# First conv transposes inside the last filter heads, gate logits from moving split rows, and eight early shared products

## What was changed

- The conv transposes of group 0 move from head 31 into head 30, and those of group 1 into head 31; they use the banks that the previous head left. VectorE adds group 0, takes its statistics and moments ahead of the product of head 30, and adds group 1 ahead of the product of head 31.
- The float32 copy of x2T is dropped. ScalarE writes the upper part only, and VectorE subtracts it, tile by tile, directly from the bank.
- The logits: the gate is split into upper and lower part, side by side in 16 columns of weights, and the rows of x2Th and x2Tl move over them (8 matmuls of 512 columns for a group). The 16 x 512 result is copied, and four small matmuls with a folding matrix bring it back to one row for each token.
- The order of the work on each engine around this changes, GpSimd's expert loads start later, and eight instead of six tiles' shared products are computed ahead of the routed experts.

```diff
-        EARLY = 6
+        EARLY = 8
-                return bank(3)
-            return bank(FRONT_USES.index((kind, pos)) % 3)
+            if kind == "conv" and pos < 2 * GT:
+                return bank((4 + pos) % 8)
+            return bank(FRONT_BANKS[FRONT_USES.index((kind, pos)) % 4])
...
+            nc.gpsimd.tensor_tensor(gate2[:, :, E_N:2 * E_N], gate[:, :, :], gateh[:, :, 0:E_N].bitcast(F32),
+                                    ALU.subtract).then_inc(sw13l_ready, 1)
...
             root2(0)
+            add_filter(FH - 2, 0)
             add_filter(FH - 1, 1)
             root2(1)
-            pool.wait_ge(filtered, FH)
-            pool.wait_ge(prod_ready, FH)
+            pool.wait_ge(xs_zeroed, 16)
+            root2(2)
+            scatter(0, 0)
+            pool.wait_ge(sh_b_ready, 2)
             load_experts(w13, w13_t, W13_EARLY, E_N, w13_in)
             load_experts(w2, w2_t, 0, E_N, w2_in)
-            pool.wait_ge(xs_zeroed, 16)
-            scatter(0, 0)
             scatter(0, 1)
-            root2(2)
...
-                nc.scalar.activation(x2T[g % 2][:, :, cols], src, ACT.Copy).then_inc(x2T_copied, 1)
-                nc.scalar.activation(x2Th[g % 2][:, :, cols], src, ACT.Copy).then_inc(x2Th_copied, 1)
+                nc.scalar.activation(x2Th[g][:, :, i * P:(i + 1) * P], src, ACT.Copy).then_inc(x2Th_copied, 1)
+            def logT_copy(g):
...
+                nc.scalar.activation(logT[g][:, :], front_bank("scores", g)[0:2 * E_N, :],
+                                     ACT.Copy).then_inc(logT_copied, 1)
...
-                    nc.vector.tensor_tensor(x2Tl[g % 2][:, :, cols], x2T[g % 2][:, :, cols],
-                                            x2Th[g % 2][:, :, cols].bitcast(F32), ALU.subtract).then_inc(x2Tl_ready, 1)
+                nc.vector.tensor_tensor(x2Tl[g][:, :, cols], front_bank("x2", pos).rearrange("p (c n) -> p c n", c=C),
+                                        x2Th[g][:, :, cols].bitcast(F32), ALU.subtract).then_inc(x2Tl_ready, 1)
...
             for i in range(GT):
-                residual2(0, i)
+                add2(0, i)
+            for i in range(GT):
+                stats2(0, i)
             moments2(0)
-            multiply_filter(FH - 1, (FH - 1) % 2)
+            multiply_filter(FH - 2, 0)
             shift2(0)
-            sum_filter(FH - 1, (FH - 1) % 2)
-            residual2(1, 0)
-            residual2(1, 1)
-            lower_x2T(0)
-            choose(0)
-            residual2(1, 2)
-            residual2(1, 3)
+            sum_filter(FH - 2, 0)
+            for i in range(GT):
+                add2(1, i)
+            multiply_filter(FH - 1, 1)
+            for i in range(GT):
+                lower_x2T(0, i)
+            sum_filter(FH - 1, 1)
+            for i in range(GT):
+                stats2(1, i)
             moments2(1)
             shared_hidden(0, 0)
             shift2(1)
-            place(0)
+            lower_x2T(1, 0)
+            lower_x2T(1, 1)
             residual2(2, 0)
             residual2(2, 1)
-            lower_x2T(1)
+            lower_x2T(1, 2)
+            lower_x2T(1, 3)
...
+            choose(0)
+            shared_hidden(0, 1)
             residual2(2, 2)
-            shared_hidden(0, 1)
             residual2(2, 3)
             moments2(2)
+            place(0)
+            shift2(2)
             choose(1)
-            shift2(2)
...
+            def gate_scores(g):
+
+                pe.wait_ge(x2Tl_ready, g * GT + GT)
+                front_free("scores", g)
+                for n, (weights, moving) in enumerate(((gate2, x2Th), (gateh, x2Tl))):
                     for c in range(C):
-                        col = (g * GT + i) * E_N
-                        last = nc.tensor.matmul(bank(LOGITS)[:, col:col + E_N], x2T[g % 2][:, c, i * P:(i + 1) * P],
-                                                gate[:, c, :], start=c == 0, stop=c == C - 1)
...
+                        last = nc.tensor.matmul(front_bank("scores", g)[0:2 * E_N, :], weights[:, c, :], moving[g][:, c, :],
+                                                start=n == 0 and c == 0, stop=n == 1 and c == C - 1)
+                last.then_inc(logT_ready, 1)
+
+            def gate_logits(g):
+
+                pe.wait_ge(logT_copied, g + 1)
+                front_free("logits", g)
+                for i in range(GT):
+                    last = nc.tensor.matmul(front_bank("logits", g)[:, i * E_N:(i + 1) * E_N],
+                                            logT[g][:, i * P:(i + 1) * P], fold[:, :], start=True, stop=True)
+                last.then_inc(logits_ready, 1)
...
-            def first_tiles():
-                pe.wait_ge(prod_ready, FH - 1)
+            def first_tiles(g):
+                pe.wait_ge(prod_ready, FH - 2 + g)
                 pe.wait_ge(conv_ready, FH // 2)
                 for i in range(GT):
-                    transpose_conv(i)
+                    transpose_conv(g * GT + i)
...
                 shared_up(g, 1, (0, 1), (1,))
                 if x2 < TILES:
+                    gate_scores(g + 1)
+                shared_up(g, 1, (2,))
+                if x2 < TILES:
                     gate_logits(g + 1)
-                shared_up(g, 1, (2,))
...
-                if 3 <= pos < TILES - EARLY - 1:
-                    shared_down(pos + EARLY + 1)
+                if 5 <= pos < TILES - 7:
+                    shared_down(pos + 7)
```

More of the change, by code:

```diff
@@ L50, in tiles_of @@
     return [(kind, g * GT + i) for i in places]
[L54 to L57, removed]
+FRONT_USES = tiles_of("x2", 0, 0, 1, 2, 3)
+FRONT_USES += [("scores", 0)] + tiles_of("x2", 1, 0, 1) + [("logits", 0)] + tiles_of("conv", 2, 0, 1)
+FRONT_USES += tiles_of("x2", 1, 2, 3) + [("scores", 1)] + tiles_of("conv", 2, 2, 3) + [("logits", 1)]
 FRONT_USES += tiles_of("conv", 3, 0, 1, 2) + tiles_of("x2", 2, 0, 1) + tiles_of("conv", 3, 3) + tiles_of("x2", 2, 2, 3)
-FRONT_USES += tiles_of("x2", 3, 0, 1, 2, 3)
+FRONT_USES += [("scores", 2), ("logits", 2)]
+FRONT_USES += tiles_of("x2", 3, 0, 1, 2, 3) + [("scores", 3), ("logits", 3)]
+FRONT_BANKS = (0, 1, 2, 6)
 class Steps:
@@ L219, in decoder_layer @@
         w2 = at("w2", 160, [P, E_N, HID // P, D], BF16)
-        x2T = [at("x2T%d" % a, 8 * a, [P, C, GT * P], F32) for a in range(2)]
-        x2Tl = [at("x2Tl%d" % a, 8 * a, [P, C, GT * P], F32R) for a in range(2)]
-        x2Th = [at("x2Th%d" % a, 16 + 8 * a, [P, C, GT * P], F32R) for a in range(2)]
+        x2Th_at, x2Tl_at = (144, 16, 24, 16), (160, 0, 8, 0)
+        x2Th = [at("x2Th%d" % g, x2Th_at[g], [P, C, GT * P], F32R) for g in range(GROUPS)]
+        x2Tl = [at("x2Tl%d" % g, x2Tl_at[g], [P, C, GT * P], F32R) for g in range(GROUPS)]
+        logT = [at("logT%d" % g, 152 if g == 0 else 203, [2 * E_N, GT * P], F32) for g in range(GROUPS)]
+        gate2 = at("gate2", 95.6875, [P, C, 2 * E_N], F32R)
+        gateh = at("gateh", 207.3125, [P, C, 2 * E_N], F32R)
+        fold = at("fold", 205.6875, [2 * E_N, E_N], F32)
         sw13h = at("sw13h", 64, [P, C, 2 * HID], F32R)
@@ L322, in decoder_layer @@
             "cT_ready", "cres_ready", "cvar_ready", "crstd_ready", "cnmr_ready", "x2_ready"))
-        x2T_ready, x2T_copied, x2Th_copied, x2Tl_ready, sw13h_ready, sw13l_ready = (sem(n) for n in (
-            "x2T_ready", "x2T_copied", "x2Th_copied", "x2Tl_ready", "sw13h_ready", "sw13l_ready"))
+        x2T_ready, logT_ready, x2Th_copied, x2Tl_ready, sw13h_ready, sw13l_ready = (sem(n) for n in (
+            "x2T_ready", "logT_ready", "x2Th_copied", "x2Tl_ready", "sw13h_ready", "sw13l_ready"))
         logits_ready, gates_ready, chosen_ready, weight_ready, rank_ready, slots_ready = (sem(n) for n in (
@@ L328, in decoder_layer @@
             "sh_a_ready", "sh_sig", "sh_silu", "sh_b_ready", "hs_ready"))
-        rows_ready, dest_ready, xs_zeroed, schedule_ready, y_row_ready = (sem(n) for n in (
-            "rows_ready", "dest_ready", "xs_zeroed", "schedule_ready", "y_row_ready"))
+        rows_ready, logT_copied, xs_zeroed, schedule_ready, y_row_ready = (sem(n) for n in (
+            "rows_ready", "logT_copied", "xs_zeroed", "schedule_ready", "y_row_ready"))
         scattered = [sem("scattered%d" % a) for a in range(RING // TOP)]
@@ L357, in early_bank @@
         def early_bank(pos):
-            return bank((0, 1, 2, LOGITS)[pos % 4])
-        LOGITS, RANK = 6, 7
-        EARLY = 6
+            return bank(FRONT_BANKS[pos % 4])
+        RANK = 7
+        EARLY = 8
         COUNTS = GROUPS * GT * E_N
@@ L376, in sum_bank @@
         def sum_bank(pos):
-            return bank(pos % 4 if pos < EARLY else (7, 4, 5, 6, 2, 3, 0, 1)[(pos - EARLY) % 8])
+            return bank(pos % 4 if pos < EARLY else (7, 4, 5, 6, 0, 1, 2, 3)[pos - EARLY])
         WORK, OUT = (4, 5, 7), 6
@@ L658, in _ @@
                                     base=0, pattern=[[1, E_N], [-1, E_N]], channel_multiplier=0).then_inc(tables_made, 1)
-            for h in range(FH - 3, FH - 1):
-                add_filter(h, h % 2)
```

(142 more changed lines are left out.)

18 lines of the change are left out of this document (5 added, 13 removed).

## The program it belongs to

```python
x = _layernorm(x + attn(x))
y = irfft(rfft(kv, n=2*L) * rfft(k, n=2*L))[..., :L]        # a causal filter for each of 32 heads
out = einsum('bhijl,bhil->bhjl', y + kv * skip, x1r)
x = _layernorm(x + out)
# mixture of experts, xt = x as 2048 x 512
scores = sigmoid(xt @ gate.T)                               # 8 columns
_, sel = top_k(scores + expert_bias, 2)
# every token goes, scaled by its score, to its two experts (bfloat16); their results are added
hs = silu(xt @ shared_w1.T) * (xt @ shared_w3.T)
out = hs @ shared_w2.T + routed
x = _layernorm(x + out)
```

## Where the time went without the edit

| what | value |
|---|---|
| median of 3 runs | 794.25 us (789.71 to 795.81) |
| profiled execution, own time | 797.04 us |
| its span | 795.4 us |
| TensorE busy | 701.4 us (88%) |
| VectorE busy | 551.4 us (69%) |
| ScalarE busy | 401.4 us (50%) |
| GpSimd busy | 381.4 us (48%) |
| chain that ended last, by engine | PE 63%, DVE 17%, ACT 6%, issue 5%, POOL 4%, DMA 3% |

### Profiler output for the unedited kernel

One profiled execution on the slowest core, in us unless ns is written; L12 is line 12 of the kernel. 1 busy time (PEld: TensorE's weight loads), 2 busy tenths in 40 slices (PEclk: granted clock), 3 DMA queues, 4 the chain that ended last, 5 costly groups with the idle time before them and its releaser, 6 DMA issues.

```text
span 795.4 us, 13862 instructions
## 1 busy us (share of the span) xinstructions
PE 701.4 (88%) x4418; PEld 498.4 (63%) x4418; DVE 551.4 (69%) x944; ACT 401.4 (50%) x1075; POOL 381.4 (48%) x325
## 2 busy tenths in 40 slices
PE   1699999999999995499999999999679997999991
PEld 0476766676776672377777777777568883555430
DVE  4456776768677575968989989988758463555275
ACT  4767787777778773212222222222536760565433
POOL 0000031130303215679999999999324552454433
PEclk9879999999999998599999999999899988999986
DMA  9899999999940002115642322424029213444283
GB/s 344 341 300 273 259 160 158 151 146 152 149 73 0 0 2 77 43 52 104 129 119 59 98 80 60 118 59 118 23 42 219 67 60 93 140 134 127 96 260 133
DMA packets 64293, 99.81 MB, mean 125 GB/s; under 512 B 3776, under 2 KB 36544, under 8 KB 63744
## 3 DMA queue, kind: packets, MB, share of 16 engines
q1 hardware_dynamic: 45440, 64.85, 35.3%
q0 software_dynamic: 18816, 34.50, 16.8%
HBM read 91.94 MB, written 50.45 MB: 179 GB/s over the span
## 4 chain that ended last, share of the span: by engine, by line
PE 63%; DVE 17%; ACT 6%; issue 5%; POOL 4%; DMA 3%; SPq 2%; DVEq 0%; POOLq 0%; ACTq 0%
PE ps L1801 21%; PE ps L1992 5%; PE ps L1639 5%; PE ps L1872 4%; PE ps L1653 4%; PE ps L1666 4%; PE ps L1805 3%; PE ps L1608 3%; POOL kv L587 2%; DVE small L1018 2%; PE ps L1845 2%; PE ps L1695 2%; PE ps L1643 2%; PE ps L1617 2%; PE ps L2033 2%
## 5 line engine op out<-in xcount | busy, mean ns | idle before, releaser
L1801 PE MATMUL ps<-kvh,toep 128*128 128x512 f32 x576 | 187.6, 407 | 7.4 <-DVE kvl L1279 7.4
L869 ACT ACTIVATE kvh<-kv 128x1024 fp32r<-128x1024 f32 x64 | 54.1, 847 | 172.0 <-POOL kv L587 172.0
L1801 PEld LDWEIGHTS ps<-kvh,toep 128*128 128x128 f32 x576 | 108.0, 190 | 45.8 <-DVE kvl L1279 11.4
L587 POOL TENSOR_TENSOR kv<-x1T,ctxT 128x1024 f32 (+1 forms) x64 | 125.4, 1978 | 6.6 <-issue 6.4
L1801 PE MATMUL ps<-kvl,toep 128*128 128x512 f32 x288 | 113.5, 394 | 0.0
L1114 DVE TENSOR_REDUCE small<-ps 128x2 f32<-128x256 f32 (+1 forms) x128 | 65.3, 552 | 65.3 <-PE ps L1643 65.2
L761 ACT ACTIVATE probs<-ps,small 128x128 f32<-128x128 f32 (+1 forms) x256 | 105.0, 440 | 3.8 <-DVE small L1114 2.4
L527 POOL TENSOR_TENSOR small<-small 128x2 f32<-128x2 f32 x7 | 4.9, 703 | 206.7 <-DVE small L1162 206.7
L1287 DVE TENSOR_TENSOR prod<-ps,ctxT 128x2048 f32<-128x2048 f32 x32 | 73.3, 2292 | 22.7 <-PE ps L1805 22.7
L769 ACT ACTIVATE probsT<-ps 128x384 f32<-128x384 f32 x128 | 56.2, 493 | 48.4 <-PE ps L1653 47.6
L1297 DVE TENSOR_REDUCE red<-prod 128x256 f32<-128x2048 f32 x32 | 73.2, 2286 | 2.3
(11 more groups left out here) (206 smaller groups left out, 1300.4 us busy)
## 6 DMA issues: line engine op xcount, KB each, us to landing
slot_dram<-kpad SPq DMA_DIRECT2D x1, 17476.0 KB, 144.1
toep_dram<-k_dram SPq DMA_DIRECT2D x1, 16384.0 KB, 69.4
toep<-toep_dram POOLq DMA_DIRECT2D x16, 1024.0 KB, 5.8
w<-w_t POOLq DMA_DIRECT2D x3, 2048.0 KB, 15.1
slot_x<-slot_dram SPq DMA_DIRECT2D x39, 128.5 KB, 2.1
ctxT<-ctx_t SPq DMA_DIRECT2D x1, 4096.0 KB, 29.8
yg<-y_dram SPq DMA_DIRECT2D x16, 256.0 KB, 3.4
out<-orow SPq DMA_DIRECT2D x16, 256.0 KB, 2.0
```

Of the source, the lines that this page charges most:

```text
L587: nc.gpsimd.tensor_tensor(kv[:, s, mc:mc + 2, :].rearrange("p c (b j i) -> p (c b) j i", b=B, i=FI), over_i(filter_cols(x1T, h)[:, rows, : ...
L1801: last = nc.tensor.matmul(bank(s * C + lc), toep[:, q, hh % 2, part, block_], moving[:, s, mc, :], start=mc == 0 and n == 0, stop=mc == lc ...
```

## Measured

Slower: a run takes 0.73% more time than it did.

The changed kernel takes 796.85 us, the median of 13 runs (793.64 to 803.26), against 791.74 us for the kernel before, again of 13 runs (788.36 to 797.1). The ratio is 1.0073 with a 95% interval of 1.005 to 1.0097: slower by 0.7%, where 780 us had been forecast. (The forecast was made from the median of 794.25 us of the first three runs, so it stands for a gain of 14 us; 14 us off 791.74 us would be 778 us.) The profiled execution took 799.59 us itself, its span is 798.0 us.

What follows compares the result with a forecast made beforehand. The prediction took a chain of waits to bound the front, mostly through TensorE, later VectorE's choice, GpSimd's scatters and the slot transfer. Experts about 11 us earlier plus 3 us in the tail gave 14 us, so 780 us, range 771 to 789.

Steps and rivals of the forecast that it cites:

- the start of the experts "about 11 us earlier": From the last filter head to the first expert matmul: 8.5 + 3 + 4 - 1 - 3 - 1, about 11 us earlier.
- The strongest counter-case of the prediction: VectorE's new order delays scores, choice and placement, 5 us in each of four groups: 800 us; slower at all given 0.05.
- VectorE's order: In group 2, scores wait for x2T's lower parts, coming tile by tile behind residuals: TensorE waits about 3 us.
- The hole behind the last head: TensorE's stops behind the last head and ahead of the second group's x2 transposes: 8.5 of 9.4 us saved.
- The 1 us that head 31 was to lose: In head 31, ahead of its transposes: a wait for VectorE's product, costing about 1 us.
- The logits: Four blocks of logits matmuls become 8 wide and four small matmuls each: 3 us saved in all.
- an undisturbed clock: Eight-matmul blocks behind the later logits: if wide moving rows avoid the lowered granted clock, 4 us more saved.
- the late logits: At the end of the front, the logits placed behind the third term cost 1 us.
- The early products: Ahead of the routed experts: two more shared products, 3.5 us, fit into the 4.30 us wait for the slots.
- The last stretch: Tail: two shared products of 1.72 us leave it, until VectorE's 1.75 us pitch sets the pace; 3 us saved.

## Looking back

### Why the prediction was wrong

The prediction gave 780 us, faster by 14 us. The kernel became slower by 5 us, 796.85 against 791.74 us.

**The main cause.** The step that failed is the start of the experts "about 11 us earlier": its sum held no term for the expert loads. The change moves two loads of 2,048 KB from ahead of GpSimd's scatters to behind the first tile's two, and behind a step that waits for the variances of group 2. With that they went out at 603.23 instead of 589.05 us. The twelve scatters issued behind them up to 621.59 us took 16.1 to 25.5 us to land, the two issued ahead of them 3.4 and 3.7 us. ScalarE needed a ring row that the slowest of them reads and stood 12.67 us, the last group's normalisation stood behind it, and TensorE stood 10.77 us. With the loads alone put ahead of the scatters again the kernel took 785.66 us, 11.2 us less; and the kernel before with its loads alone moved behind the first scatters took 800.74 us, 9.1 us more than before. The strongest counter-case of the prediction was another one, VectorE's order at 5 us in each group; what it cost was small, see below. In the traces the experts started 6.5 us later than before, not 11 us earlier; the 10.77 us hole and the first stop that stayed (6.13 us, the next item) add up to 16.9 us, nearly all of these 17.5 us.

The Trainium skill bears on this in DMA: Bandwidth & Descriptors, section "Two DMAs through the same engine are not ordered": within one queue of one DMA engine descriptors start in order, but are pipelined, and only the completion semaphore says that data has landed. The trace fits this: loads and scatters are both issued by GpSimd, and the 25.52 us scatter, issued 1.6 us behind the second load's end of issue, landed at 632.84 us, about 1 us behind that load. It does not prove it: the scatter issued just ahead of that one landed at 629.2 us (605.98 + 23.2), before the second load. From 608 to 624 us the DMA engines were busy without a pause and moved 207 GB/s, and no run separates a wait in the queue from a wait for busy engines.

**The hole behind the last head.** The prediction counted 8.5 of 9.4 us as saved: the 5.97 us stop behind head 31 and the 3.44 us stop ahead of the second group's x2 transposes. The second went. The first did not: 3.54 + 1.71 + 0.88 = 6.13 us. The chain of residual, statistics and root was moved beside the filter matmuls, but GpSimd started the root, the step from the variances to the factors of the normalisation, only at 562.03 us, although its input was there at about 555.5, because GpSimd did 4.72 us of weight subtractions first, and these had to wait for a transfer. VectorE stood 5.40 us behind it. With the root alone moved ahead of these subtractions the kernel took 791.98 us, 4.9 us less than the changed kernel, and the stops fell to 3.05 us. The 1 us that head 31 was to lose to the wait for VectorE's product is there, at 1.17 us: the row names no releaser, but the product ended at 557.72 us (555.43 + 2.29) and the transposes start at 557.82 us.

**The logits.** The forecast was 3 us saved, and about 4 us from an undisturbed clock. The four blocks fell from 15.0 us (1.85 + 1.84 + 3.64 + 3.63 + 4.04) to about 11.4, each 1.85 us of wide matmuls and 1.0 us of small ones: right. The third term of the shared expert's hidden layer (the lower part of the rows with the upper part of the weights) had three slow blocks of eight matmuls. They took 2.09, 2.01 and 2.00 us instead of 3.38, 3.29 and 3.76: right also, 4.3 us. The granted clock of these three stretches was 0.56, 0.60 and 0.50 before, and 1.00 in all three in the changed kernel. But part of it was lost at other places, because the stops stayed. Behind the 6.13 us of stops the granted clock was 0.50 from 572.19 to 577.45 us, the lower of the two levels (1.2 GHz), and three groups of four matmuls took 2.05, 1.91 and 1.91 us, where undisturbed ones take 1.08. In the 10.77 us hole the granted clock fell too, it was 0.50 from 630 to 636 us, across the hole's end, and the first eight transposes behind it took 1.97 us instead of 1.07. With both the loads and the root moved, the longest stop is 2.17 us and the granted clock is 0.95 from the end of the heads to 600 us and 1.00 from there to the early products. The Trainium skill (TensorE: Matmul & The Clock Gate, section "HAM oscillation — how this bites in real kernels") tells of matmuls that run cold after each wait for a DMA. The hole here and the 1.97 us behind it agree: TensorE waited for ScalarE, and ScalarE for a scatter.

**VectorE's order.** It was to cost 3 us in group 2, and the late logits 1 us. TensorE's waits on the lower parts of the rows (x2Tl) are 0.86 + 1.14 us and that on the copied logits is 1.44 us, 3.4 us in all, spread over groups 1 and 2: right in size. What the late logits of the last group cost, no row shows by itself.

**The early products.** Eight instead of six take 13.89 us instead of 10.46 us, and the wait for the first slots is 1.24 us instead of 4.30 us: they fit, as forecast.

**The last stretch.** It was to gain 3 us by two products of 1.72 us less. From the first routed sum to the end it took 39.85 us against 39.95: nothing. TensorE's timeline shows where they went, first in the kernel before, from the first routed sum (line 2041) to the first of the remaining products (line 2033):

```profile
755.45 1.26 PE L2041 MATMUL ps<-yg,identb 128*128 128x512 bf16 x4 [0.56 <-DMA yg<-y_dram]
757.88 2.05 PE L2041 MATMUL ps<-yg,identb 128*128 128x512 bf16 x4 [1.18 <-DMA yg<-y_dram]
760.30 3.78 PE L2033 MATMUL ps<-sw,hsT 128*128 128x512 f32 x4 [0.37 <-DVE y L1554]
```

The same in the changed kernel, where the sums are line 2089 and the products line 2081:

```profile
758.15 0.61 PE L2089 MATMUL ps<-yg,identb 128*128 128x512 bf16 x2 [0.46 <-DMA yg<-y_dram]
...
761.89 1.28 PE L2089 MATMUL ps<-yg,identb 128*128 128x512 bf16 x4 [0.98 <-DMA yg<-y_dram]
766.49 3.78 PE L2081 MATMUL ps<-sw,hsT 128*128 128x512 f32 x4 [3.32 <-DVE y L1592]
770.06 1.06 PE L2089 MATMUL ps<-yg,identb 128*128 128x512 bf16 x2
770.92 2.49 PE L2081 MATMUL ps<-sw,hsT 128*128 128x512 f32 x4
```

The first of the remaining products now stands behind the sum of the sixth tile instead of the fourth, and it waits 3.32 us for VectorE to free a bank. It starts 8.3 us behind the first routed sum (766.49 - 758.15) instead of 4.9 us (760.30 - 755.45), and again runs at 3.78 us. Two products fewer, 3.5 us later: the two cancel. The other traces bear this out: the start is 8.1 us behind in the three kernels that put the loads, the root or both ahead in the changed kernel, and 4.6 us in the kernel before with late loads. The whole stretch took 38.48 to 39.85 us in the four kernels with the new order, 37.6 and 39.95 us in the two with the old one. No run changed the last stretch alone.

In sum, most of the savings counted were real, but the places of two pieces of GpSimd's work, the loads and the root of group 0, hid them. With both moved ahead the experts start 10.4 us earlier than in the kernel before (114.15 against 124.57 us behind the last product of head 29), close to the 11 us forecast. The kernel then took 782.5 us, 9.1 us less than the kernel before, against the 14 us forecast; the 3 us of the last stretch are missing in this. That 782.5 us is close to the 780 us of the forecast is in part luck, since the forecast started from 794.25 us, and more runs put the kernel before at 791.7 us.

### What to carry to other kernels

In this kernel, moving two large loads moved the landing of every small transfer issued behind them. So when a diff moves a load, ask which buffer waits for the landing of the transfers behind it, and which engine's order hangs on that buffer. When a chain is pulled forward beside other work, follow it over every engine in order; a 1 us step on GpSimd that stands behind 4.7 us of unrelated work, itself behind a transfer, keeps the whole chain where it was. And work taken from a last stretch counts only if the first item left there can start as early as before.

### What was not expected of the hardware

Two loads of 2,048 KB took 14.9 and 27.3 us to land, and a scatter issued behind them took 25.52 us, while the two issued just ahead of them took 3.4 and 3.7 us. In the kernel before, the same delay is there (19.0 us for the slowest scatter), but it ends before anyone needs the row. How long a scatter took went with how much of the loads was still to land when it was issued: of the twelve behind the loads, the first four took 23.1 to 25.5 us and the last two 16.1 and 16.6 us. Whether they waited in the queue or for the DMA engines, which were moving about 207 GB/s, stays open.
